# Attention block in fp16 halves: another buffer for the first row's key/query sums, and another place for their low halves

**Profile.** One profiled execution on the slowest core, in us unless ns is written; L12 is line 12 of the kernel. 1 busy time (PEld: TensorE's weight loads), 2 busy tenths in 40 slices (PEclk: granted clock), 3 DMA queues, 4 the chain that ended last, 5 costly groups with the idle time before them and its releaser, 6 DMA issues.

```text
span 1926.0 us, 25675 instructions
## 1 busy us (share of the span) xinstructions
PE 1887.9 (98%) x9987; PEld 981.6 (51%) x9987; DVE 1267.1 (66%) x2402; ACT 896.8 (47%) x1178; POOL 612.3 (32%) x399
## 2 busy tenths in 40 slices
PE   8799999999999999999999999999999999999999
PEld 4444646446464554646446464554645446464454
DVE  7875666667667575676667657575676666667563
ACT  4444453535446254553535546254553535545251
POOL 1403434143342323433143342323433043341320
PEclk9899999999999999999999999999999999999999
DMA  4035061451605326061351715326062351615224
GB/s 175 23 61 158 15 155 51 72 148 31 161 28 117 103 49 170 6 157 57 66 153 23 164 34 101 118 44 167 9 151 69 66 153 23 163 35 86 90 45 109
DMA packets 350842, 173.67 MB, mean 90 GB/s; under 512 B 274920, under 2 KB 340480, under 8 KB 350720
## 3 DMA queue, kind: packets, MB, share of 16 engines
q1 hardware_dynamic: 350672, 172.02, 36.7%
q10 hardware_dynamic: 48, 0.01, 0.0%
HBM read 71.32 MB, written 33.55 MB: 54 GB/s over the span
## 4 chain that ended last, share of the span: by engine, by line
PE 84%; DVE 11%; issue 2%; ACT 1%; DMA 0%; SPq 0%; POOL 0%; DVEq 0%; ACTq 0%
PE bank L962 28%; PE bank L964 28%; PE bank L963 28%; DVE tmp L703 2%; DVE mid L743 2%; DVE mid L694 1%; DVE tmp L712 1%; ACT tmp L453 1%; DVE tmp L709 1%; DMA xs<-in_x 0%; DVE xl L637 0%; DVE st L585 0%; DVE al L841 0%; DVE bl L879 0%; DVE rinv L737 0%
## 5 line engine op out<-in xcount | busy, mean ns | idle before, releaser
L963 PE MATMUL bank<-ptl,uu 128*128 128x512 f16 x1024 | 388.1, 379 | 0.0
L964 PE MATMUL bank<-pth,uu 128*128 128x512 f16 x1024 | 388.1, 379 | 0.0
L962 PE MATMUL bank<-pth,uu 128*128 128x512 f16 x1024 | 388.1, 379 | 0.0
L962 PE MATMUL bank<-xh,top 128*128 128x512 f16 x896 | 340.6, 380 | 3.6 <-DVE mx L703 2.5
L964 PE MATMUL bank<-xh,top 128*128 128x512 f16 x896 | 340.3, 380 | 0.0
L963 PE MATMUL bank<-xl,top 128*128 128x512 f16 x896 | 340.1, 380 | 0.0
L325 POOL TENSOR_TENSOR top<-top 128x512 f32<-128x512 f32 x30 | 60.9, 2029 | 642.2 <-ACT top L384 642.2
L962 PE MATMUL bank<-bh,xh 128*128 128x257 f16 x896 | 246.0, 275 | 16.2 <-DVE mid L694 11.0
L964 PE MATMUL bank<-bh,xl 128*128 128x257 f16 x896 | 245.3, 274 | 0.0
L963 PE MATMUL bank<-bl,xh 128*128 128x257 f16 x896 | 245.1, 274 | 0.0
L743 DVE SCALAR_TENSOR_TENSOR mid<-tmp,rsc,mid 128x1024 f16<-128x1024 f32 x128 | 179.0, 1408 | 45.6 <-ACT mid L464 45.6
(11 more groups left out here) (158 smaller groups left out, 2705.7 us busy)
## 6 DMA issues: line engine op xcount, KB each, us to landing
ob<-in_x SPq DMA_DIRECT2D x128, 256.0 KB, 3.5
out<-ob SPq DMA_DIRECT2D x128, 256.0 KB, 3.2
xs<-in_x SPq DMA_DIRECT2D x15, 2048.0 KB, 9.0
pth<-in_L_conv_qkv_w SPq DMA_DIRECT2D x8, 256.0 KB, 4.5
xs<-in_x SPq DMA_DIRECT2D x4, 512.0 KB, 7.7
pth<-mid SPq DMA_TRANSPOSE x128, 3.3
ptl<-mid SPq DMA_TRANSPOSE x128, 3.3
ptl<-in_L_conv_proj_w SPq DMA_DIRECT2D x1, 1024.0 KB, 10.5
```

Source lines behind the costliest of these rows:

```text
L962: mm(dst, wh, mh, start=(start and k == 0), stop=False, skip_group_check=True)
L963: mm(dst, wh, ml, start=False, stop=False, skip_group_check=True)
L964: ins = mm(dst, wl, mh, start=False, stop=(stop and k == n - 1), skip_group_check=True)
```

**Timings so far.**

| | before |
|---|---|
| median of 3 runs | 1926.43 us (1926.04 to 1926.51) |
| profiled execution's own time | 1927.71 us |
| its span in the profile | 1926.0 us |
| granted TensorE clock, mean | 0.994 |
| TensorE busy | 1887.9 us, 98% |
| VectorE busy | 1267.1 us, 66% |
| ScalarE busy | 896.8 us, 47% |
| GpSimd busy | 612.3 us, 32% |
| chain that ended last | PE 84%, DVE 11%, issue 2%, ACT 1% |

**Reference program.**

```python
hn = group_norm(x, gamma, beta)                      # 32 groups
q, k, v = split(einsum('bchw,oc->bohw', hn, qkv_w) + qkv_b)
attn = softmax(q^T k / sqrt(512))                    # 1024 x 1024
out = x + einsum('bchw,oc->bohw', attn v, proj_w) + proj_b
```

**Patch.** For every image but the first, the eight slabs of row 0 of t (four results of the products and four sums) lie in `mid`, the buffer that later holds u's parts and the probabilities, instead of in `tmp`; row 1 stays in `tmp`, and its waits for row 0's readers are dropped. In `mid` row 0 shares its place with u's parts, so ScalarE's first part of pair 1 waits for row 0's low halves. The low half of row 0's sums moves from ahead of the value pairs into pair 0, behind its third sum. Row 1's low halves, before one of 3 and one of 4 slabs in pairs 1 and 2, become one of 3, one of 2 and one of 2 slabs in pairs 1, 2 and 3.

```diff
+    T_LO = 2 * TR + 1
+    C11, C21, C22, C12, S1, S2, S3, S4 = range(8)
...
-        et, tf = tmp[:, 0:3, :], tmp[:, 3:11, :]
+        et = tmp[:, 0:3, :]
+        tf_mid = mid[:, 0:8 * H].rearrange("p (a n) -> p a n", n=H)
+
+        def apart(b):
+            return b[1] > 0
+
+        def tf(b, r):
+            return tf_mid if r == 0 and apart(b) else tmp[:, 3:11, :]
...
             def t_sums(b, r):
...
-                if r > 0:
-                    wait(pool, t_lo, 2 * TR, b, 2 * r)
+                f = tf(b, r)
+                if r > 0 and not apart(b):
+                    wait(pool, t_lo, T_LO, b, 2 * r)
...
             def t_c11(b, r):
                 wait(act, full["t"], NP * TR, b, NP * r + 5)
-                if r > 0:
+                if r > 0 and not apart(b):
                     wait(act, t_sum, 4 * TR, b, 4 * r - 1)
-                    wait(act, t_lo, 2 * TR, b, 2 * r - 1)
+                    wait(act, t_lo, T_LO, b, 2 * r - 1)
...
             def u_first(b, j):
                 wait(act, full["u"], NP * UJ, b, NP * j + 1)
+                if j == 1:
+                    wait(act, t_lo, T_LO, b, 2)
...
                 elif k == 2:
                     own(2)
-                    if r > 0:
+                    if r > 0 and not apart(b):
                         wait(dve, t_sum, 4 * TR, b, 4 * r - 3)
...
                 elif k == 3:
-                    if r > 0:
+                    if r > 0 and not apart(b):
                         wait(dve, t_sum, 4 * TR, b, 4 * r)
...
             def t_low(b, r, k):
-                s = slice(0, 3) if k == 0 else slice(3, NP)
-                wait(dve, t_hi, 2 * TR, b, 2 * r + k + 1)
+                s, f = (slice(0, 3), slice(3, NP), slice(3, 5), slice(5, NP))[k], (0, S1, S1, S3)[k]
+                wait(dve, t_hi, 2 * TR, b, 2 * r + min(k, 1) + 1)
...
-                t_low(b, 0, 1)
                 for j in range(UJ):
                     for k in range(3):
                         u_part(b, j, k)
-                    if 1 <= j < 3:
-                        t_low(b, 1, j - 1)
+                    t_low(b, (0, 1, 1, 1)[j], (1, 0, 2, 3)[j])
                     u_part(b, j, 3)
                     u_part(b, j, 4)
...
-                wait(pe, t_lo, 2 * TR, b, 2 * TR)
+                wait(pe, t_lo, T_LO, b, T_LO)
                 for j in range(SJ):
                     s_pair(b, j)
```

More of the change, by code:

```diff
@@ L306, in t_sums @@
                 wait(pool, ev["t_dve"], PER["t_dve"], b, 5 * r + 5)
-                if r > 0:
-                    wait(pool, t_lo, 2 * TR, b, 2 * r)
-                g.tensor_tensor(tf[:, 3, :], tf[:, 7, :], tf[:, 2, :], ALU.add).then_inc(t_sum, 1)
-                g.tensor_tensor(tf[:, 5, :], tf[:, 0, :], tf[:, 7, :], ALU.subtract).then_inc(t_sum, 1)
+                f = tf(b, r)
+                if r > 0 and not apart(b):
+                    wait(pool, t_lo, T_LO, b, 2 * r)
+                g.tensor_tensor(f[:, S1, :], f[:, C12, :], f[:, C22, :], ALU.add).then_inc(t_sum, 1)
+                g.tensor_tensor(f[:, S3, :], f[:, C11, :], f[:, C12, :], ALU.subtract).then_inc(t_sum, 1)
                 wait(pool, t_sum, 4 * TR, b, 4 * r + 1)
-                g.tensor_tensor(tf[:, 4, :], tf[:, 3, :], tf[:, 0, :], ALU.subtract).then_inc(t_sum, 1)
+                g.tensor_tensor(f[:, S2, :], f[:, S1, :], f[:, C11, :], ALU.subtract).then_inc(t_sum, 1)
                 wait(pool, t_sum, 4 * TR, b, 4 * r + 3)
-                g.tensor_tensor(tf[:, 6, :], tf[:, 1, :], tf[:, 4, :], ALU.subtract).then_inc(t_sum, 1)
+                g.tensor_tensor(f[:, S4, :], f[:, C21, :], f[:, S2, :], ALU.subtract).then_inc(t_sum, 1)
             def u_low(b, j):
@@ L403, in t_c11 @@
                 wait(act, full["t"], NP * TR, b, NP * r + 5)
-                if r > 0:
+                if r > 0 and not apart(b):
                     wait(act, t_sum, 4 * TR, b, 4 * r - 1)
-                    wait(act, t_lo, 2 * TR, b, 2 * r - 1)
-                a.activation(tf[:, 0, :], bk("t", r, 1)[:, :], ACT.Identity, bias=ta[:, r:r + 1]).then_inc(ev["t_act"], 1)
+                    wait(act, t_lo, T_LO, b, 2 * r - 1)
+                a.activation(tf(b, r)[:, C11, :], bk("t", r, 1)[:, :], ACT.Identity, bias=ta[:, r:r + 1]).then_inc(ev["t_act"], 1)
             def t_high(b, r, k):
@@ L412, in t_high @@
                     wait(act, ev["t_dve"], PER["t_dve"], b, 5 * r + 4)
-                    a.activation(th[:, r, 0:3, :], tf[:, 0:3, :], ACT.Copy, scale=FT).then_inc(t_hi, 1)
+                    a.activation(th[:, r, 0:3, :], tf(b, r)[:, 0:3, :], ACT.Copy, scale=FT).then_inc(t_hi, 1)
                 else:
                     wait(act, t_sum, 4 * TR, b, 4 * r + 4)
-                    a.activation(th[:, r, 3:NP, :], tf[:, 3:NP, :], ACT.Copy, scale=FT).then_inc(t_hi, 1)
+                    a.activation(th[:, r, 3:NP, :], tf(b, r)[:, S1:S4 + 1, :], ACT.Copy, scale=FT).then_inc(t_hi, 1)
             def u_first(b, j):
                 wait(act, full["u"], NP * UJ, b, NP * j + 1)
+                if j == 1:
+                    wait(act, t_lo, T_LO, b, 2)
                 if j >= 2:
@@ L652, in t_part @@
                     own(2)
-                    if r > 0:
+                    if r > 0 and not apart(b):
                         wait(dve, t_sum, 4 * TR, b, 4 * r - 3)
-                    ins = v.tensor_tensor(tf[:, 2, :], bk("t", r, 5)[:, :], et[:, 2, :], ALU.add)
+                    ins = v.tensor_tensor(tf(b, r)[:, C22, :], bk("t", r, 5)[:, :], et[:, 2, :], ALU.add)
                 elif k == 3:
-                    if r > 0:
+                    if r > 0 and not apart(b):
                         wait(dve, t_sum, 4 * TR, b, 4 * r)
-                    ins = v.tensor_tensor(tf[:, 1, :], et[:, 2, :], bk("t", r, 4)[:, :], ALU.subtract)
+                    ins = v.tensor_tensor(tf(b, r)[:, C21, :], et[:, 2, :], bk("t", r, 4)[:, :], ALU.subtract)
                 else:
-                    ins = v.scalar_tensor_tensor(out=tf[:, 7, :], in0=bk("t", r, 5)[:, :], scalar=ta[:, r:r + 1],
+                    ins = v.scalar_tensor_tensor(out=tf(b, r)[:, C12, :], in0=bk("t", r, 5)[:, :], scalar=ta[:, r:r + 1],
                                                  in1=et[:, 1, :], op0=ALU.add, op1=ALU.add)
@@ L665, in t_low @@
             def t_low(b, r, k):
-                s = slice(0, 3) if k == 0 else slice(3, NP)
-                wait(dve, t_hi, 2 * TR, b, 2 * r + k + 1)
+                s, f = (slice(0, 3), slice(3, NP), slice(3, 5), slice(5, NP))[k], (0, S1, S1, S3)[k]
+                wait(dve, t_hi, 2 * TR, b, 2 * r + min(k, 1) + 1)
                 v.scalar_tensor_tensor(out=tl[:, r, s, :].rearrange("p s n -> p (s n)"),
-                                       in0=tf[:, s, :].rearrange("p s n -> p (s n)"), scalar=FT,
+                                       in0=tf(b, r)[:, f:f + s.stop - s.start, :].rearrange("p s n -> p (s n)"), scalar=FT,
                                        in1=th[:, r, s, :].rearrange("p s n -> p (s n)"),
```

**Forecast.** TensorE was taken to bound the kernel, with only its stops to be won: 1.03 us an image won, 0.25 given back, 0.78 x 15 = 11.7 us less, so 1914.7 us, between 1909.5 and 1921.5.

**Outcome.** Run time went up by 0.53%.

The changed kernel took 1936.69 us (median of 6 runs, 1936.17 to 1937.59) against 1926.47 us before (6 runs): a ratio of 1.0053, 95% interval 1.0040 to 1.0066. It is slower by about 10.2 us, where 11.8 us less than before had been forecast.

The account below looks back on a forecast made before the run.

Parts of the forecast that it names:

- What bounds the kernel: Whole kernel: TensorE sets the end, never resting for long where the change acts; only its stops can be won.
- The two stops that the change removes: Value pairs' last products: TensorE's waits for VectorE's third sums, 0.64 and about 0.39 us, should both go.
- VectorE's work is the same; in each pair its sums and a low half fit into a pair's 42 matmuls, 4.7 us: Value pairs: VectorE's unchanged work, low half included, fits within each pair's 4.7 us of matmuls, so both stops should go.
- I count 0.25 us an image given back: Pair 1's third sum and the scores' start: late low halves and GpSimd's earlier sums return 0.25 us an image.
- The free waits of row 1 [...] I count none of it: Row 1's dropped waits: they cost TensorE 1.5 us in two waits at most; no gain counted.
- The way to a slower kernel: Pair 1 and scores' start: low halves stretched by GpSimd's moved sums cost 0.8 us each; 1935 us, slower chance 0.06.

**Why the prediction was wrong.**

In the value stage (from TensorE's first matmul of the value product to its first of the scores) TensorE works through 4 pairs, 0 to 3; a low half is VectorE's instruction that makes the second float16 part of up to 4 slabs of 512 columns of a row (`t_low`).

The main cause of the 10.2 us lost: the change moved VectorE's low half of row 0 behind pair 0's third sum and at the same time, by the other buffer, set GpSimd's sums for row 1 free to run at that moment. The two engines block each other there: the low half takes 3.37 us instead of 2.28, and TensorE stops twice in pair 1, 0.79 us in an image (the last). With GpSimd's sums for row 1 cut to 8 of their 512 columns in images 2 to 16, and nothing else changed, the low half took 2.28 us again and the kernel 1924.67 us, beside 1927.49 for the kernel before: without this collision the change gains (ratio 0.9985 against 1.0053), and the value stage of images 2 to 16 takes 19.10 instead of 19.92 us, 12.3 us in all. Two smaller causes add to it, the last low half ahead of the scores (about 7 us) and the first image (3.4 us by the traces of before and after, about 4.6 us by the kernel times with its low half put back). What the removed stops won, 15.4 us, is less than the three together; no run had all three taken away.

- **What bounds the kernel: right.** TensorE stays busy for 98% of the span, and the difference is that of its stops.
- **The two stops that the change removes, 1.03 us an image or 15.4 us: right.** In the last image neither is left after: pair 0's and pair 3's last products start on time.
- **"VectorE's work is the same; in each pair its sums and a low half fit into a pair's 42 matmuls, 4.7 us": wrong.** This is the step that failed. It took the low half at the length that it had in its old place. Behind pair 0's third sum it took 3.37 us, and with the five sums that follow it (2.2 us) that is 5.6 us, more than the 4.7 us of a pair; at its old 2.28 us it would have fitted.
- **"I count 0.25 us an image given back": mis-sized, and the second half of the same fault.** It named both places, but gave no row for the size. What was given back is 1.41 us in the last image: 0.79 in pair 1 and 0.62 at the start of the scores. With row 1's low halves put back to 3 and 4 slabs in pairs 1 and 2, and none in pair 3, the kernel took 1927.99 us, and the value stage 19.45 instead of 19.92 us: cutting the second one in two, with its last piece in pair 3, cost 7 us in 15 images.
- **The first image, not counted at all: missed.** The forecast summed over 15 images. In the first both rows share a buffer, GpSimd waits for the moved low half, and TensorE stood still for 3.15 us and soon after ran 3.3 us at a granted clock of 0.50. With that one low half put back ahead of the pairs the kernel took 1932.77 us, 4.6 us less by the ratios (1.0029 against 1.0053).
- **"The free waits of row 1 [...] I count none of it": wrong.** They are worth more than TensorE's own waits showed. With the buffer alone, and all low halves in their old places, the kernel took 1922.17 us, 5.3 us less than before (ratio 0.9975): GpSimd was done with its sums 0.3 us earlier, its next work was in the way of row 1's low half for 0.3 us less (2.68 instead of 2.99 us), and pair 3's stop fell from 0.39 to 0.08 us.
- **The way to a slower kernel: its mechanism came in pair 1, and only there.** It named low halves stretched by GpSimd's moved sums that hold up pair 1 and the start of the scores by 0.8 us each, 1935 us. In pair 1 it was 0.79 us, by that mechanism. At the start of the scores it was 0.62 us, but with GpSimd's sums cut to 8 columns 0.55 us of it stayed: there it is the place of the last low half. That 1935 us lies near the 1936.69 us measured is in part luck, as the first image, which it did not count, made up for the smaller stops. It was given a chance of 0.06, though the trace of before had the sign of it: a low half of 2.28 us in one place and of 2.99 in another, for the same 4 slabs, the second issued 0.85 us before GpSimd was done with u's low halves.

The new places need the other buffer, but the buffer does not need them: with the new places alone, and one buffer, the kernel took 1982.73 us (one run), since every image then had the first image's stop, and with the buffer alone it was faster than before. What stays open is the exact share of the first image: the clock's falls in it come at other points from kernel to kernel.

**What to carry to other kernels.**

Before a VectorE instruction with two inputs in SBUF is moved, look at what GpSimd runs at its new time, and above all at what the same change sets free there; the same instruction with different lengths in a trace (2.28, 2.99) was the mark of such a collision here. A part that is moved and a part that is freed are to be timed apart: here the buffer alone gained 5.3 us, the places alone lost some 56, and together they lost 10. A condition that leaves out the first pass (here the shared buffer of image 1) needs a sum of its own.

**What the hardware showed that had not been expected.**

- Which engine waits is decided by a fraction of a microsecond. With GpSimd 0.05 us ahead, VectorE's low half took 3.37 us; with VectorE 0.34 us ahead it took 2.28 and GpSimd's sum 3.07 instead of 1.27 us. In the Trainium skill's "SBUF — State Buffer", section "Who interferes with whom", it is likewise the order of issue that decides who blocks; both orders here agree.
- A stop of 3 us of TensorE can cost twice: after the stop of 3.15 us in the first image the granted clock was 0.50 for 3.3 us, which at 0.21 instead of 0.11 us a matmul is about 1.6 us more. It did not come each time: with one buffer in all images, each of images 2 to 16 had a stop as long, and the value stage took 22.5 us in nine of them and 23.5 to 23.6 us in six.
